# A decoder layer on one core: maxima handed over in halves, softmax sums inverted before they are spread, feed-forward products in 512-wide tiles, late filler products, new engine orders

### What is the reference?

```python
def reference(x, ctx, mask, ...):
    # 1: gated linear attention with decay, 16 heads of 16
    q, k, v = silu(x @ Wq), silu(x @ Wk), silu(x @ Wv)
    scores  = einsum("bchd,bshd->bhcs", q, k) * D          # D: causal decay, one 128-row chunk
    o = einsum("bhcs,bshd->bchd", scores, v) * sigmoid((x @ Wg1) @ Wg2)
    x = layernorm(x + (group_rmsnorm(o) * norm_w) @ Wo)
    # 2: cross attention over the 256 columns, 16 heads of 8, softmax in float32
    q, k, v = Wq x + bq, Wk ctx + bk, Wv ctx + bv
    dot  = mask * (einsum("bhdt,bhds->bhts", q, k) / sqrt(8)) - (1 - mask) * 1e6
    amap = softmax(dot, axis=-1) * mask
    x = layernorm(x + einsum("bhts,bhds->bhdt", amap, v))
    # 3: feed-forward with ternary weights (groups of 64), 1024 hidden
    gate, up = split(x @ ternary(w_gate_up).T)
    h = silu(gate) * up
    return layernorm(x + rms_norm(h) @ ternary(w_proj).T)
```

### Which lines change?

- Maxima of batches 1 to 7 are split, turned and moved in two halves of four heads' pairs each (before: only batch 7).
- The sums of the softmax come out of TensorE as 128x32 (one column per head and half), are inverted at that size, spread to 128x256 by GpSimd and turned back by TensorE; ScalarE copies the numerators to SBUF beside it. Before, TensorE spread them to 128x256 and VectorE inverted that.
- A feed-forward tile holds 512 columns of gate (two blocks of 128 hidden rows) or 512 of up, where it held 256 of each; tanh and the two VectorE steps run on 512 columns.
- KEEP_END adds 14 filler products after the last exponentials.
- The last layer norm of a pair is applied by ScalarE, as one scale and bias, which GpSimd makes.
- Fills of the padded v move from VectorE to GpSimd; loads, decay powers and their masks are split into pieces with their own stages.
- The lists of all five engines are in a new order.

```diff
@@ -64,7 +64,7 @@
 TILE_OF = [0, 2, 1, 3]
 W_CHUNKS = 12
 W_COLS = 512
-HALF_FROM = 7
+HALF_FROM = 1
 
 
 
...
-        EXP 7 4, EXP 7 5, UP 2 7, EXP 7 6, EXP 7 7, AV_LAST 7, MIX 7, DOWN 2 2, SSQ 2, DOWN 2 3, X2T 3, UP 3 0, UP 3 1, UP 3 2, UP 3 3, UP 3 4,
-        UP 3 5, UP 3 6, DOWN 3 0, UP 3 7, DOWN 3 1, DOWN 3 2, SSQ 3, DOWN 3 3
...
+        UP 2 5, MAXT 7 1, EXP 7 2, UP 2 6, EXP 7 3, UP 2 7, EXP 7 4, EXP 7 5, DEN 6, EXP 7 6, EXP 7 7, DOWN 2 1, MIX 6, AV_LAST 7, DOWN 2 2, DEN 7,
+        KEEP_END 0, DOWN 2 3, KEEP_END 1, MIX 7, KEEP_END 2, KEEP_END 3, SSQ 2, KEEP_END 4, X2T 3, KEEP_END 5, KEEP_END 6, KEEP_END 7, UP 3 0, UP 3 1,
+        UP 3 2, UP 3 3, UP 3 4, UP 3 5, UP 3 6, KEEP_END 8, DOWN 3 0, UP 3 7, KEEP_END 9, KEEP_END 10, KEEP_END 11, DOWN 3 1, DOWN 3 2, KEEP_END 12,
+        KEEP_END 13, SSQ 3, DOWN 3 3
...
-        DOTS 7 3, STATS2 5, DOTS 7 4, MAXT 7 0, DOTS 7 5, X2L 2, HID 2 0, HID 2 1, DOTS 7 6, HID 2 2, DOTS 7 7, HID 2 3, MAXT 7 1, HID 2 4, HID 2 5,
-        HID 2 6, MIX 6, STATS2 6, HID 2 7, MIX 7, SSQ 2, STATS2 7, FIN 2, STORE 2, X2L 3, HID 3 0, HID 3 1, HID 3 2, HID 3 3, HID 3 4, HID 3 5,
...
+        DEN 5, DOTS 7 2, MIX 5, DOTS 7 3, STATS2 5, DOTS 7 4, MAXT 7 0, DOTS 7 5, X2L 2, DOTS 7 6, HID 2 0, HID 2 1, DOTS 7 7, HID 2 2, MAXT 7 1,
+        HID 2 3, HID 2 4, HID 2 5, HID 2 6, DEN 6, HID 2 7, MIX 6, DEN 7, STATS2 6, MIX 7, SSQ 2, STATS2 7, FIN 2, X2L 3, HID 3 0, HID 3 1, HID 3 2,
...
-        rden = sb("rden", [P, D])
+        rden, rden_wide = sb("rden", [P, 2 * XH]), sb("rden_wide", [P, D])
...
+            def load_wq():
+                sp.dma_start(wq_s[:, :, :], wq.rearrange("(c d) e -> d c e", c=DC)).then_inc(wq_in, 16)
+
+            def load_decay():
+                sp.dma_start(ld_b[:, :], log_decay.partition_broadcast(P)).then_inc(ld_in, 16)
+
+            def load_wk():
+                sp.dma_start(wk_s[:, :, :], wk.rearrange("(c d) e -> d c e", c=DC)).then_inc(wk_in, 16)
+
             def load_w_attention():
-                sp.dma_start(wq_s[:, :, :], wq.rearrange("(c d) e -> d c e", c=DC)).then_inc(wq_in, 16)
-                sp.dma_start(ld_b[:, :], log_decay.partition_broadcast(P)).then_inc(ld_in, 16)
-                sp.dma_start(wk_s[:, :, :], wk.rearrange("(c d) e -> d c e", c=DC)).then_inc(wk_in, 16)
                 sp.dma_start(wg1_s[:, :, :], wg1.rearrange("(c d) e -> d c e", c=DC)).then_inc(w_in, 16)
                 sp.dma_start(wv_s[:, :, :], wv.rearrange("(c d) e -> d c e", c=DC)).then_inc(w_in, 16)
 
                 sp.wait_ge(g1_zero, 2)
                 sp.dma_start(wg2_s[0:HD, :], wg2).then_inc(w_in, 16)
 
-            def load_late():
+            def load_raw():
                 load_w(0)
                 load_w(1)
...
+            def keep_busy_end(i):
+
+                if i == 0:
+                    pe.wait_ge(exp_made, XH * B)
                 mm(logit_ps[1][:, :], still[:, 0:P], still[:, :], start=True, stop=True)
...
 
-            def mix(b):
+            def turn_den(b):
 
                 if b == 0:
                     pe.wait_ge(cols_made, 3)
+                    pe.wait_ge(ident_made, 1)
                 pe.wait_ge(av_copied, b + 1)
                 bank_free(WORK_BANK["MIX"])
-                for o, pick in ((0, pick_num), (D, pick_den)):
+                for tc in range(2):
                     for g in range(2):
-                        last = mm(work("MIX")[:, o:o + D], pick[:, g, :], av_s[:, g * D:(g + 1) * D], start=g == 0, stop=g == 1)
+                        last = mm(work("MIX")[:, D + tc * XH:D + (tc + 1) * XH], av_s[:, g * D + tc * P:g * D + (tc + 1) * P], pick_den[:, g, 0::XD],
+                                  start=g == 0, stop=g == 1)
+                for g in range(2):
+                    last = mm(work("MIX")[:, 0:D], pick_num[:, g, :], av_s[:, g * D:(g + 1) * D], start=g == 0, stop=g == 1)
+                last.then_inc(den_mm, 1)
+                read_out[WORK_BANK["MIX"]] = (y_made, b + 1)
+
+            def mix(b):
+                pe.wait_ge(den_wide, b + 1)
+                pe.wait_ge(num_copied, b + 1)
+                for tc in range(2):
+                    last = mm(work("MIX")[:, D + tc * P:D + (tc + 1) * P], rden_wide[:, tc * P:(tc + 1) * P], ident[:, :], start=True, stop=True)
                 last.then_inc(pick_mm, 1)
-                read_out[WORK_BANK["MIX"]] = (y_made, b + 1)
 
...
-                for half in range(2):
-                    row = half * FH + f * P
+                j, is_up = divmod(f, 2)
+                for k in range(2):
+                    row = is_up * FH + (2 * j + k) * P
                     steps = [(c, part) for c in range(DC) for part in (x2h, x2l)]
                     for at, (c, part) in enumerate(steps):
-                        last = mm(ps[:, half * NB:(half + 1) * NB], wgu_s[:, c, row:row + P], part[:, c, :],
+                        last = mm(ps[:, k * NB:(k + 1) * NB], wgu_s[:, c, row:row + P], part[:, c, :],
                                   start=at == 0, stop=at == len(steps) - 1)
                 last.then_inc(up_mm, 1)
-                read_out[name] = (h_made, FC * n + f + 1)
+                read_out[name] = (h_made if is_up else h_gated, 4 * n + j + 1)
...
-            def decay_powers():
-
-                act.wait_ge(ld_in, 16)
-                act.wait_ge(delta_made, 1)
-                for g, group in enumerate(HEAD_GROUPS):
-                    for j, h in enumerate(group):
-                        last = fn(decay[:, g, j * P:(j + 1) * P], delta, ACT.Exp, scale=ld_b[:, h:h + 1])
+            def decay_powers(g):
+
+                if g == 0:
+                    act.wait_ge(ld_in, 16)
+                    act.wait_ge(delta_made, 1)
+                for j, h in enumerate(HEAD_GROUPS[g]):
+                    last = fn(decay[:, g, j * P:(j + 1) * P], delta, ACT.Exp, scale=ld_b[:, h:h + 1])
                 last.then_inc(decay_exp, 1)
...
-                if b:
+                if b or half:
                     act.wait_ge(max_moved, 48 * (turned(b, half) - 1))
                 fn(max_t[rows, :], work("MAXT")[rows, 0:P], ACT.Copy).then_inc(max_turned, 1)
 
             def av_last(c):
                 act.wait_ge(av_mm, 4 * (c + 1))
                 if c:
-                    act.wait_ge(pick_mm, c)
+                    act.wait_ge(den_mm, c)
                 fn(av_s[:, :], av_ps[:, :], ACT.Copy).then_inc(av_copied, 1)
+
+            def copy_num(b):
+                act.wait_ge(den_made, b + 1)
+                if b:
+                    act.wait_ge(r2_made, b)
+                fn(y_s[:, :], work("MIX")[:, 0:D], ACT.Copy).then_inc(num_copied, 1)
...
+            def store(n):
+                act.wait_ge(rstd3_made, n + 1)
+                for beta in range(2):
+                    fn(y3[:, beta, :], y3[:, beta, :], ACT.Identity, bias=nm3[:, beta:beta + 1], scale=rstd3[:, beta:beta + 1]).then_inc(out_made, 1)
...
-            def setup():
+            def gate_zero():
                 v.memset(g1T[:, :], 0.0).then_inc(g1_zero, 1)
                 v.memset(wg2_s[:, :], 0.0).then_inc(g1_zero, 1)
+
+            def group_sums():
                 after(v.memset(group_ones[:, :], 0.0))
                 after(v.memset(group_ones[0:GROUP, 0:GROUP], 1.0))
                 v.memset(group_ones[GROUP:P, GROUP:P], 1.0).then_inc(ones_made, 1)
 
-                v.memset(v1_pad[:, :, :, :], 0.0).then_inc(pads_made, 1)
-
-                for st in k_st:
-                    v.memset(st[:, :, :].rearrange("r s t -> r (s t)").bitcast(U32), 0x3F803F80).then_inc(stacks_made, 1)
-                dve.wait_ge(pads_made, 1)
-
-            def pads():
-
-                for k in range(3):
-                    after(v.memset(v_pad[k][:, :, :, :], 0.0))
-                    after(v.memset(v_pad[k][:, :, 0::2, 8:16], 1.0))
-                    v.memset(v_pad[k][:, :, 1::2, 24:32], 1.0).then_inc(pads_made, 1)
+            def stack_ones(k):
+                v.memset(k_st[k][:, :, :].rearrange("r s t -> r (s t)").bitcast(U32), 0x3F803F80).then_inc(stacks_made, 1)
...
+            def den(b):
+                dve.wait_ge(den_mm, b + 1)
+                if b:
+                    dve.wait_ge(den_wide, b)
+                v.reciprocal(rden[:, :], work("MIX")[:, D:D + 2 * XH]).then_inc(den_made, 1)
+
             def mix(b):
                 dve.wait_ge(pick_mm, b + 1)
-                after(v.reciprocal(rden[:, :], work("MIX")[:, D:2 * D]))
-                if b:
-                    dve.wait_ge(r2_made, b)
-                v.tensor_tensor(y_s[:, :], work("MIX")[:, 0:D], rden[:, :], ALU.mult).then_inc(y_made, 1)
+                v.tensor_tensor(y_s[:, :], work("MIX")[:, D:2 * D], y_s[:, :], ALU.mult).then_inc(y_made, 1)
...
-                j, k = divmod(f, 2)
-                ps = up_bank(n, f)[1]
-                h = hid_of(n, j)[:, k * NB:(k + 1) * NB]
-                dve.wait_ge(th_up, FC * n + f + 1)
```

(82 more changed lines are left out.)

166 lines of the change are left out of this document (87 added, 79 removed).

### What did one profiled run look like?

One profiled execution on the slowest core, in us unless ns is written; L12 is line 12 of the kernel. 1 busy time (PEld: TensorE's weight loads), 2 busy tenths in 40 slices (PEclk: granted clock), 3 DMA queues, 4 the chain that ended last, 5 costly groups with the idle time before them and its releaser, 6 DMA issues.

```text
span 321.8 us, 6680 instructions
## 1 busy us (share of the span) xinstructions
PE 265.4 (82%) x2383; PEld 172.9 (54%) x2392; DVE 238.5 (74%) x407; ACT 159.2 (49%) x264; POOL 155.0 (48%) x267
## 2 busy tenths in 40 slices
PE   4979887998768998897899987798978699975961
PEld 1667554654335554555486654466644276554961
DVE  7756787688897786979787768988868865425573
ACT  7523522373634444754366554656454677641350
POOL 6374673685571288104357954454443304544051
PEclk9799999799985899999999999999999999976796
DMA  6724034522403031221232213123102200000101
GB/s 182 217 73 120 27 83 105 155 75 74 147 10 110 5 101 34 82 50 31 65 95 79 58 35 86 45 63 99 36 30 52 70 4 2 3 0 0 35 0 34
DMA packets 24568, 20.67 MB, mean 64 GB/s; under 512 B 5471, under 2 KB 19927, under 8 KB 24535
## 3 DMA queue, kind: packets, MB, share of 16 engines
q1 hardware_dynamic: 24534, 20.24, 23.0%
HBM read 15.79 MB, written 4.24 MB: 62 GB/s over the span
## 4 chain that ended last, share of the span: by engine, by line
PE 35%; DVE 11%; issue 10%; ACT 6%; POOL 4%; SPq 2%; DMA 1%; POOLq 0%; DVEq 0%; ACTq 0%
PE work_ps L833 8%; ACT e_all L970 4%; PE av_ps L778 4%; DVE row_max L1227 4%; PE logit_ps L758 4%; PE dots_ps L733 4%; PE work_ps L803 3%; PE sum_ps L855 2%; SPq L405 1%; PE work_ps L718 1%; PE work_ps L690 1%; PE dots_ps L833 1%; PE work_ps L636 1%; POOL hl L1467 1%; DVE rden L1245 1%
## 5 line engine op out<-in xcount | busy, mean ns | idle before, releaser
L1227 DVE TENSOR_REDUCE row_max<-dots_ps 128x4 f32<-128x1024 f32 x64 | 78.1, 1220 | 22.6 <-PE dots_ps L733 20.2
L970 ACT ACTIVATE e_all<-logit_ps 128x1024 f32<-128x1024 f32 x64 | 65.5, 1023 | 49.2 <-PE logit_ps L758 36.5
L778 PE MATMUL av_ps<-e_all,v_pad 128*32 128x256 f32 x512 | 34.2, 385 | 1.3 <-ACT e_all L970 1.2
L1467 POOL TENSOR_TENSOR hl<-hid,hh 128x512 fp32r<-128x512 f32 x14 | 17.9, 1283 | 33.8 <-ACT hh L1027 31.8
L833 PE MATMUL work_ps<-x2h,wgu_s 128*128 128x256 f32 x112 | 29.9, 302 | 4.2 <-issue 2.5
L758 PE MATMUL logit_ps<-q_st,k_st 57*128 57x256 bf16 x256 | 25.4, 277 | 9.4 <-ACT e_all L970 9.0
L733 PE MATMUL dots_ps<-k_st,q_st 54*128 54x256 bf16 x256 | 25.5, 278 | 8.4 <-DVE row_max L1227 6.2
L833 PE MATMUL work_ps<-x2l,wgu_s 128*128 128x256 f32 x112 | 28.2, 287 | 0.0
L833 PEld LDWEIGHTS work_ps<-x2h,wgu_s 128*128 128x128 f32 x112 | 22.1, 197 | 8.4 <-issue 5.3
L562 PE MATMUL logit_ps<-still 128*128 128x512 bf16 x61 | 20.6, 427 | 3.8 <-DVE xq_s L1208 1.5
L733 PEld LDWEIGHTS dots_ps<-k_st,q_st 54*128 54x128 bf16 x256 | 7.9, 95 | 29.2 <-DVE row_max L1227 15.7
(11 more groups left out here) (215 smaller groups left out, 601.9 us busy)
## 6 DMA issues: line engine op xcount, KB each, us to landing
hid<-in_wguT SPq DMA_DIRECT2D x8, 256.0 KB, 3.8
xk_dram<-xk_parts SPq DMA_DIRECT2D x8, 192.0 KB, 2.4
k_st<-xk_dram SPq DMA_DIRECT2D x32, 48.0 KB
xq_dram<-xq_parts SPq DMA_DIRECT2D x8, 192.0 KB, 2.2
q_st<-xq_dram SPq DMA_DIRECT2D x32, 48.0 KB
xT_s<-in_xT SPq DMA_DIRECT2D x4, 256.0 KB, 3.5
ctx_s<-in_ctx_in SPq DMA_DIRECT2D x4, 256.0 KB, 3.1
mask_b<-in_mask SPq DMA_DIRECT2D x4, 256.0 KB, 4.3
```

The lines of the kernel that those rows point to most:

```text
L778: last = mm(av_ps[32 * j:32 * j + 32, o * D:(o + 1) * D], v_pad[c % 3][:, half, 8 * r + SLOT_OF[2 * q + m], :], e_s[(4 * q + 2 * m + r) % ...
L970: fn(e_all[:, at:at + 1024], logit_pair[:, :], ACT.Exp, scale=DOT_SCALE).then_inc(exp_made, 2)
L1227: v.tensor_reduce(maxima, dots_pair[:, :].rearrange("p (r a s) -> p r a s", r=2, a=2), AX.X, ALU.max).then_inc(max_made, 2)
L1467: g.tensor_tensor(flat(hl[j % 2]), hid_of(n, j), flat(hh[j % 2]).bitcast(F32), ALU.subtract).then_inc(h_split, 1)
```

### What were the times without the change?

| what | before |
|---|---|
| median of 3 runs | 323.83 us (323.18 to 323.86) |
| the profiled execution | 323.48 us, its span 321.8 us |
| PE / DVE / ACT / POOL busy | 265.4 / 238.5 / 159.2 / 155.0 us |
| mean granted TensorE clock | 0.937 |

### Faster or slower?

New time over old: 0.9595, so faster.

The changed kernel took 312.55 us (median of four, 310.2 to 316.21) against 323.5 us, so the medians differ by 11.0 us. Executions of either kernel fall into shorter and longer ones, and every ratio here compares the shorter ones alone, with a 95% interval, while a time is the median of all. The ratio is 0.9595 with an interval of 0.9537 to 0.9653, so about 4% or 13 us. The profiled execution took 314.87 us, with a mean granted clock of 0.946; the two shortest, 310.20 and 310.22 us, had 0.960 and left no trace. In a later round the kernel before had an execution of 321.01 us at a mean clock of 0.958; beside 310.20 us at 0.960 that makes 10.8 us, so some of the 13 us may be the clock's.

The account below looks back on a forecast made before the run. VectorE and TensorE were taken to nearly share the bound in the middle. Terms 3 + 1 + 1 + 2 + 0.5 - 0.5 = 7 us off 323.8 gave 317 us, range 309.5 to 323.5.

Parts of the forecast that it names:

- The middle: 3 us for VectorE's relief: In the middle, VectorE has some 10 us less but TensorE keeps its load; counted as 3 us gained.
- The middle: 1 us for exponentials that start after half a batch's maxima: In the middle, exponentials need wait only for half a batch's maxima; counted as 1 us gained.
- a danger: Three added handovers per batch in fixed-order queues, and fillers, cost about 1.3 us a batch, ending at 327 us; slower 0.13.
- VectorE's own numbers: On VectorE: reciprocals 12 us less, gate steps 0.69 us at 512 columns, some 5 us less; split maxima add 7 us.
- The wider feed-forward tiles: Gate steps on VectorE go from about 0.42 us at 256 columns to 0.69 us at 512, some 5 us less.
- Late fillers: 2 us: In the tail, fillers behind the last exponentials give back 2 us in the last pair's first feed-forward product and small products.
- The start: 1 us: At the start, padding fills leave VectorE and loads and decay come in pieces; 1 us gained.
- The tail: Everything lies on the path: fillers gain 2 us, last reciprocal 0.5 us, two small GpSimd steps before the store cost 0.5 us.

### Why the forecast had the side right and the size wrong

The forecast was 7 us off, 317 us; the medians differ by 11.0 us, and the ratio of 0.9595 is 13 us of 323.5. The main cause of the gain is in the middle, the stretch from the first to the last exponential, which fell from 182.7 to 172.2 us because TensorE's idle time in it fell from 23.9 to 14.1 us at nearly the same busy time (158.8 and 158.1 us). Of these 9.8 us, 5.8 are waits of the second score products for ScalarE's exponentials (9.0 to 3.2 us). In the forms that were run, neither the new lists nor the new work brought it alone. With only VectorE's inversions shortened in the old lists (224 of 256 columns left out) the stretch was 181.1 us and TensorE's idle time 23.5 us; with all the new work put into the old lists next to the stages it came from the kernel took 370.1 us; with the old work in the new lists 376.6 us. Lists fitted anew to the old work were not tried.

- **The middle: 3 us for VectorE's relief.** This is the step that failed, and as a way of counting, not only in size: with the 1 us of the next point the forecast had 4 us for a stretch that gave 10.5. It took 10 us off VectorE's queue and priced it at a rate. The runs show no such rate. In the old order 11 us less of inversions brought a ratio of 0.9958 (0.9900 to 1.0016), nothing that can be told; in the new order about as much put back at the same place (1.41 us in each of eight batches) cost 10.9 us of the middle and brought the ratio to 1.0112. Nor was it TensorE's wait for VectorE's maxima that shrank (4.9 to 4.7 us), but the one for the exponentials. The removed work is worth what the order makes of it. Half of what the added work cost was waiting (TensorE idle 14.1 to 19.2 us), half was TensorE's clock (0.99 to 0.96, busy 158.1 to 163.9 us for the same products).
- **The middle: 1 us for exponentials that start after half a batch's maxima.** This is the other term of the same step. The first exponentials of batches 1 to 6 now start 19 to 30 us behind that batch's first maxima, where it was 24 to 37 us, and with whole maxima in the new lists TensorE stood 24.3 us in front of the DMAs that bring them and the kernel took 370.6 us. That shows that the new order stands on the halves. It does not give them a price of their own, since no order was fitted to whole maxima with the rest of the change kept.
- **The new order itself** had no term in the sum. The forecast spoke of the lists only as a danger (handovers in fixed queues that could end at 327 us). The danger is real: with all the new work placed next to its old stages TensorE waited 12.5 us for GpSimd's spread, and the kernel took 370 us. In the changed kernel, where they are placed well, that wait is 1.0 us.
- **VectorE's own numbers** were near: the inversions went from 14.0 to 2.9 us (forecast 12 us less; one takes 357 ns and not an eighth of 1754), a gate step over 512 columns takes 686 ns (0.69 us forecast), and VectorE in all has 14.0 us less where some 10 were forecast.
- **The wider feed-forward tiles**, counted among VectorE's relief. Alone in the old order the tiles gave a ratio of 0.9975 (0.9918 to 1.0032); taken out of the new order they cost 1.1 us of the middle, for 2.5 us of VectorE's work (4.7 us by the medians).
- **Late fillers: 2 us.** The traces show 0.4 us. The last pair's first feed-forward product takes 3.76 us with them and 3.75 us without, 3.62 us in the kernel before; the tail, behind the start of the last exponential, is 38.8 us with them and 39.2 us without. The medians differ by 4.0 us (312.55 and 316.56), so whether they do more is open. The Trainium skill says, in TensorE: Matmul & The Clock Gate, section What's actually happening, that the throttled state is the default and activity releases it; the traces agree in the middle, where the run with 1.41 us more per batch on VectorE, and so more waits of TensorE, had 0.93 in stretches that ran at 1.00 without them. In the tail the fourteen fillers released it too late for the first product, but in time for most of the sixteen behind it (2.01 us at 0.94 with them, 2.42 us at 0.77 without).
- **The start: 1 us.** The first exponential starts at 99.1 us before and at 102.1 us in the traced execution of the changed kernel, and between 99.5 and 103.1 us in all seven traces with the new start, against 99.1 to 106.2 us in four with the old. No gain of the start can be told from them. Where the two shortest executions, 310.2 us at a mean clock of 0.960, save their 4.7 us against the traced one is open, as they left no trace.
- **The tail** went from 40.0 to 38.8 us, for a forecast of 2 us.

What stays open is how the 10.5 us divide between halves, inversions and lists. The sums and the halves, each undone alone in the new order, cost more of the middle than the whole change brought (13.0 and 55.6 us), so shares cannot be added up.

### What carries over to other kernels?

In a kernel whose engines follow fixed lists, do not price a shorter operation by how busy its engine is; find the engine whose idle time would shrink, here TensorE with 23.9 us in the middle, and ask which wait of it the operation ends. If none, the work will turn into idle time of its own engine until the lists are moved, and then it may be worth nearly all of its length, as the 11.3 us added to the new order cost 10.9 us of the middle. Change work and order together and measure both, and do not take what an undone part costs in an order made for it as what it brought.

### What did the runs show of the hardware?

- A reciprocal in float32 from PSUM took 357 ns for 128x32, 1408 ns for 128x200 and 1757 ns for 128x256, 6.25 ns per column; VectorE's multiplication of 128x256 took 424 ns. The Trainium skill says, in VectorE: DVE Perf Modes, section First, the fixed hardware budget, that the reciprocal is an iterative divide with a repeat count of 8. The traces agree that a column of it is several times dearer: (1757 - 357) / 224 = 6.25 ns, beside (686 - 417) / 256 = 1.05 ns for a gate step.
- More waiting of TensorE in the middle came with a lower clock, so it was paid twice. With 11.3 us put into VectorE's queue, TensorE's idle time rose by 5.1 us, and its products took 5.8 us longer by the lower granted clock (0.93 instead of 1.00 in the stretch from 150 to 175 us). With the halves undone it is 35 us more of idle time and 20.6 us more of busy time at 0.86.
